# Moving the shifted-row statistics on VectorE and the shift transfers in the DMA queue

## The edit

In the DMA queue, `shift_tokens(2K-1)` now stands ahead of `move_values(2K+1)`, and `shift_tokens(2K)` ahead of `move_values(2K+2)`; both moves stood ahead of both shifts. In the loop on VectorE, `statistics(K-3)` goes from its place between two steps of the norms' inversion to a place eleven calls later, right ahead of `add_mlp(K-4)`. It acts on pairs 0 to 4; the statistics of pairs 5 to 7 stand behind the loop, and stay.

```diff
@@ sync @@
             for K in PAIRS:
+                shift_tokens(2 * K - 1)
                 move_values(2 * K + 1)
+                shift_tokens(2 * K)
                 move_values(2 * K + 2)
-                shift_tokens(2 * K - 1)
-                shift_tokens(2 * K)
@@ vector @@
                 invert_norms(2 * K - 2, 6)
-                statistics(K - 3)
                 invert_norms(2 * K - 2, 7)
                 sine_queries(2 * K - 1)
                 bias(2 * K - 3, 0)
...
                 scale_keys(2 * K - 2)
                 sine_keys(2 * K - 1)
                 sum_keys(2 * K - 1)
+                statistics(K - 3)
                 add_mlp(K - 4)
                 invert_norms(2 * K - 1, 0)
                 take_keys(2 * K - 2)
```

## The computation

```python
def shift_token(t):
    t1, t2 = jnp.split(t, 2, axis=-1)
    t2 = jnp.pad(t2, ((0, 0), (1, 0), (0, 0)))[:, :-1]
    return jnp.concatenate([t1, t2], axis=-1)

def _layer(x, wqkv, qs, ksc, wo, lg, lb, w1, b1, w2, b2):
    ...
    o = local_attention(q, k, v)
    o = o.transpose(0, 2, 1, 3).reshape(b, n, INNER)
    x = x + o @ wo
    h = shift_token(x)
    mu = h.mean(-1, keepdims=True)
    var = h.var(-1, keepdims=True)
    h = (h - mu) / jnp.sqrt(var + 1e-05) * lg + lb
    h = h @ w1 + b1
    a, g = jnp.split(h, 2, axis=-1)
    h = a * jax.nn.gelu(g, approximate=False)
    x = x + h @ w2 + b2
    return x
```

## The kernel as it stood

| | |
|---|---|
| time, median of 3 runs | 461.93 us (461.92 to 463.41) |
| span of the profiled execution, slowest core | 459.9 us (cores: 455.3 to 459.9) |
| TensorE, matmuls busy | 410.5 us (89%) |
| VectorE busy | 355.0 us (77%) |
| ScalarE busy | 304.5 us (66%) |
| GpSimd busy | 160.1 us (35%), nearly all after 230 us |
| chain that ended last: "DMA w_XH<-H" | 2% of the span |

### One profiled run, no edit

One profiled execution on the slowest core, in us unless ns is written; L12 is line 12 of the kernel. 1 busy time (PEld: TensorE's weight loads), 2 busy tenths in 40 slices (PEclk: granted clock), 3 DMA queues, 4 the chain that ended last, 5 costly groups with the idle time before them and its releaser, 6 DMA issues. The chain is left out here.

```text
span 459.9 us, 10022 instructions; the slowest of 8 cores (455.3 to 459.9 us)
## 1 busy us (share of the span) xinstructions
PE 410.5 (89%) x3245; PEld 287.3 (62%) x3245; DVE 355.0 (77%) x1227; ACT 304.5 (66%) x824; POOL 160.1 (35%) x157
## 2 busy tenths in 40 slices
PE   1999989999999999999997877959898999799786
PEld 0356556666666676556574655747776777676675
DVE  4476678777777766688834998978999999789864
ACT  2577677666766856687631265857988889687741
POOL 0920024000000000000001577875878787569620
PEclk9999999999999999999999997988999999799999
DMA  7211222111101101111000011111010202010101
GB/s 207 67 45 37 79 61 61 29 41 45 35 28 47 47 15 33 47 46 48 25 0 25 21 27 24 31 30 31 19 29 21 54 8 55 5 42 9 25 17 36
DMA packets 21747, 17.83 MB, mean 39 GB/s; under 512 B 11028, under 2 KB 16064, under 8 KB 21696
## 3 DMA queue, kind: packets, MB, share of 16 engines
q1 hardware_dynamic: 21696, 17.19, 14.1%
HBM read 11.94 MB, written 0.59 MB: 27 GB/s over the span
## 5 line engine op out<-in xcount | busy, mean ns | idle before, releaser
L584 DVE CUSTOM_DVE_ANT_0 biased<-sc_ps,dist 128x512 f32<-128x512 f32 x128 | 83.8, 684 | 17.4 <-PE sc_ps L307 17.3
L495 ACT ACTIVATE prob<-biased,negmax 128x512 f32<-128x512 f32 x128 | 91.4, 719 | 2.8 <-DVE negmax L584 2.8
L525 ACT ACTIVATE PT<-pt_ps 128x512 f32<-128x512 f32 x64 | 37.9, 593 | 58.9 <-PE pt_ps L323 55.5
L323 PE MATMUL pt_ps<-ident,prob 128*128 128x128 f32 x512 | 68.5, 275 | 2.2 <-DVE PT L632 1.3
L323 PEld LDWEIGHTS pt_ps<-ident,prob 128*128 128x128 f32 x512 | 58.1, 140 | 15.0 <-issue 4.7
L632 DVE COPY PT<-pt_ps 128x512 f32<-128x512 f32 x64 | 44.1, 689 | 27.0 <-PE pt_ps L323 25.1
L954 POOL MEMSET w_kT<- 128x512 f32 x1 | 0.5, 527 | 177.6 <-POOLq L188 177.6
L1464 ACT ACTIVATE w_prob<-w_biased,w_negmax 128x128 f32<-128x128 f32 x128 | 49.8, 397 | 17.0 <-DVE w_negmax L1603 17.0
L344 PE MATMUL o_ps<-PT,V 128*64 128x512 f32 x256 | 59.9, 601 | 1.2 <-DVE PT L632 0.8
L1009 POOL TENSOR_TENSOR w_prob<-w_prob,w_rinv 128x512 f32<-128x512 f32 x32 | 36.3, 1133 | 38.3 <-DVE w_rinv L1612 38.3
L344 PEld LDWEIGHTS o_ps<-PT,V 128*64 128x64 f32 x256 | 16.4, 136 | 32.5 <-issue 21.0
(11 more groups left out here) (211 smaller groups left out, 988.2 us busy)
## 6 DMA issues: line engine op xcount, KB each, us to landing
Rs<-r_rows SPq DMA_DIRECT2D x32, 128.0 KB, 2.9
w_V_even<-w_V SPq DMA_DIRECT2D x28, 128.0 KB, 2.3
r_rows<-rinvT SPq DMA_DIRECT2D x64, 1.0 KB
l_rope<-in_c_rope_dram SPq DMA_DIRECT2D x2, 512.0 KB, 4.0
xnT<-in_L_ffn_wqkv_dram SPq DMA_DIRECT2D x3, 256.0 KB, 3.4
spare_third<-in_L_ffn_wqkv_dram SPq DMA_DIRECT2D x3, 256.0 KB, 3.3
l_w<-in_L_ffn_w_dram SPq DMA_DIRECT2D x2, 341.0 KB
X<-in_x_dram SPq DMA_DIRECT2D x2, 256.0 KB, 3.3
```

Source lines behind the costliest of these rows:

```text
L323: ins = nc.tensor.transpose(pt_ps[:, h, q * P:(q + 1) * P], prob[:, g % 2, NT * h + q, k * P:(k + 1) * P], ident[:])
L495: nc.scalar.activation(prob[:, g % 2, i, :], biased[:, n % BIASED, :], ACT.Exp, bias=negmax[:, n % 16:n % 16 + 1], scale=-1.0, accum_out=s ...
L525: nc.scalar.activation(PT[:, 0, n % PTN, :], pt_ps[:, 0, :], ACT.Copy).then_inc(pt_copied[0], 1)
L584: nc.vector.tensor_tensor_reduce(out=biased[:, n % BIASED, :], in0=sc_ps[:, n % SC_BANKS, :], in1=dist[:, c:c + S], scale=slope(head), sca ...
```

## Timing with the edit

Faster: a run takes 0.76% less time than it did.

The changed kernel takes 457.74 us, the kernel before, run beside it, 461.06 us (medians of 8 runs each). The ratio is 0.9924, with a 95% interval of 0.9897 to 0.9950: faster by 0.76%, about 3.5 us. The ratio leaves out three disturbed runs (one before and two after, 486.8 to 496.5 us), which the medians still hold.

A forecast was written before the change was run, and what follows sets the result against it. VectorE, TensorE and GpSimd hand work to one another, none busy throughout; VectorE's waits lie on the path setting the end. Waits of 1.96 + 1.43 us plus 1 us for statistics made 4.4, 3.5 kept: 458.4 us, range 455.3 to 462.2.

The forecast's parts named there:

- The wait of pair 0, 1.96 us: VectorE stands still 1.96 us for the shifted rows ahead of pair 0's statistics; the change takes this off whole.
- the rows would land 1.5 us earlier: In the DMA queue, issuing the shifts first makes the shifted rows land about 1.5 us earlier.
- two moves: Ahead of the first shift, the DMA queue waited for the value rows and issued two moves, so it left at 299.69 us.
- The wait of pair 4, 1.43 us: VectorE stands still 1.43 us for the shifted rows ahead of pair 4's statistics; the change takes this off whole.
- The statistics' place, 0.2 us gained in each of five pairs: Statistics leave the stretch ahead of the inversion's last step, returning ahead of the keys' copy: 0.2 us a pair, 1 in all.
- the prediction's rival: On VectorE, moved statistics delay the copy of the keys by 0.75 us in each of five pairs; slower by over 0.5%: 0.10.
- The price of the statistics themselves: On VectorE, a pair's statistics take 0.75 us, as 0.49 and 0.25 us overlapping a little.
- The loss to GpSimd and TensorE, 0.9 us kept back: In the stack, GpSimd and TensorE are close behind, so some of the 4.4 us is lost and 3.5 us kept.
- The later move of value rows: Each turn's second value move is delayed by most of a turn; rows still land some microseconds ahead of the mix.
- The strongest way to the other side, 465.6 us: After the inversion GpSimd or TensorE bounds; removed waits give nothing, statistics cost 3.7 us; slower by over 0.5%: 0.10.

## Looking back

### Why the prediction was right, and where its steps were not

The prediction was 458.4 us, 3.5 us under the kernel before; measured were 457.74 us and a ratio of 0.9924, which is about 3.5 us. The total holds, and so does its main term; the others miss in both directions, and that their misses cancel is luck.

**The main cause.** In the kernel before, VectorE reached the statistics of the first pair of rows some 2 us before the shifted rows had landed, on every core (1.91 to 2.56 us), and the next step of the norms' inversion, which GpSimd waits for, stood behind them. With the statistics moved for that pair alone, and the queue as before, the kernel has the gain of the whole change: a ratio of 0.9916 (0.9881 to 0.9952) against 0.9924 (0.9897 to 0.9950).

**The wait of pair 0, 1.96 us: right, but only a part.** The prediction read it on core 0, the slowest, and took it off whole. On core 2, where it was 2.18 us, the stretch across it shortened by 2.16 us. That the rows would land 1.5 us earlier was a little low: with the queue's order changed alone, they were there 3.81 us after the addition in place of 5.78. What held the first shift back was the wait for the value rows and one move of two transfers, not two moves. The prediction missed what stands behind the wait, a term that it put at nothing. TensorE has little to do during the wait, and its granted clock then fell from full (2.4 GHz) to a mean of 0.61 and 0.54 in two stretches of 4 us, that is for the most part to its lower level of 1.2 GHz. When idle matmuls held the clock at 1.00 and the wait was left in place, the half turn behind the wait took 12.56 us in place of 14.63. The change gets 1.17 us of these 2.07 us, since on core 2 its clock still falls, but for a shorter time (13.46 us); on three cores on which it stayed at 1.00 there, the same half turn took 12.62 to 12.65 us. The Trainium skill says in "TensorE: Matmul & The Clock Gate", Part 1 (The HAM clock gate), that a clock gate passes half or all of the pulses of 2.4 GHz by how busy the engine has lately been. The trace agrees: from 305 to 309 us TensorE was busy for 1.1 of 4 us, and from 309 us on the clock was at 0.50.

**The wait of pair 4, 1.43 us: on the wrong scale.** It is no property of every core: six of the eight cores did not show it before, and their gain has no such term. In that execution it appeared where the issue of a value transfer ahead of the shifts took long, on core 0 1.98 us in place of 0.6 us, and on core 3 1.56 us. On core 0 it cost more than its length: the turn's half across it took 10.00 us in place of 8.63 on core 2, and the next one, with a clock of 0.50 in one stretch of 4 us, 15.64 in place of 12.90. From the first to the last scaling of the queries core 0 gains 6.96 us by the change and core 3 4.96 us, the other six 2.6 to 4.2 us. Core 0 was the slowest of that execution, at 459.9 us. As the metric is the slowest core, this may be why the time gained somewhat more than the 3.05 us of core 2's turns; no run isolates it. In the traces of the changed kernel, and of the kernels with one half of the change, this wait is on no core.

**The statistics' place, 0.2 us gained in each of five pairs: wrong.** With the shifts issued first and the statistics left in their old place, the turn of a pair takes 21.33 us; with the statistics moved as well it takes 21.52 us. The half turn ahead of the inversion gains 0.47 us (8.42 to 7.95), but the other half loses 0.66 us (12.91 to 13.57). In that other half GpSimd's scaling of the probabilities waits 1.11 us for VectorE in place of 0.45. So the prediction's rival, that the statistics come back ahead of the copy of the keys and delay what stands behind, is what happens in each turn, at 0.19 us in place of 0.75. Against the kernel before, whose turns of pairs 1 to 3 took 21.54, 21.34 and 21.55 us, the 21.52, 21.50 and 21.53 us after gain nothing. The price of the statistics themselves was read about right: 0.49 and 0.25 us do not overlap in the rows, and take 0.77 us with the gap between them.

**The loss to GpSimd and TensorE, 0.9 us kept back: right in kind.** After the change, the scaling of the queries across the wait of pair 0 follows GpSimd's own rotation without a gap and waits no longer for VectorE. When the queue's order was changed alone, the statistics in front cost only 0.17 us in that half turn, and GpSimd waited 0.15 us.

**The later move of value rows: right.** The prediction reckoned that the second value move of each turn, issued most of a turn later, would still land some microseconds ahead of the mix that reads it. On core 2 the move of unit 10 went out at 366.47 us before, 27.7 us ahead of its mix at 394.17 us, and at 382.55 us after, 9.4 us ahead of its mix at 391.90 us. Its second transfer followed at 383.18 us, and such transfers landed 2.2 to 3.8 us after their issue there, so, as an estimate from these figures, 4.9 us or more were left. The mix waits for no transfer in the trace after.

**The strongest way to the other side, 465.6 us:** that GpSimd or TensorE is the bound right after the inversion, so that the removed waits give nothing while the statistics delay the copy of the keys. It did not come about, because its condition fails: the removed wait of pair 0 was not hidden behind GpSimd, and the half turn across it shortened by 2.16 us on core 2.

The two halves of the change do the same job. With the queue's order alone the ratio was 0.995 (0.992 to 0.998), with the statistics alone 0.9927 (0.9887 to 0.9967), and with both 0.9924: the times do not tell them apart, and in the traces core 2 gains 3.27, 3.03 and 3.05 us.

### What to carry to other kernels

When a wait for a transfer stands in a list that is worked in order, count the steps up to which the data are not needed: here either issuing the transfer ahead of others that nobody needs yet, or asking for it later, removed the wait (2.18 us to 0.21 us, and to none), and doing both gained nothing more. Compare turns and not sums: on core 2, one turn of eight held the whole gain. VectorE's list has no MLP work yet in that turn, which may be why it came early there; no run tests that. And where TensorE is starved by such a wait, look at the granted clock behind it: here the slow matmuls cost 2.07 us, about as much as the wait of 2.18 us. The Trainium skill has the first of these as a rule in "DMA: Bandwidth & Descriptors", Rules for kernel authors: issue the DMA early and wait on its semaphore late. The trace agrees: with the statistics 5.3 us behind the inversion's last step in place of ahead of it, none of the wait was left.

### What the runs showed of the hardware that was not expected

- The granted clock fell although TensorE had work between two short gaps. In the kernel before, core 2, the longest gaps around the fall at about 309 us were 2.06 and 2.54 us, with four transposes between them:

```profile
307.52 0.66 PE L1142 MATMUL w_q_ps<-ident,w_q_raw 128*128 128x128 f32 x4 [2.06 <-POOL w_q_raw L1002]
310.72 1.09 PE L1155 MATMUL w_k_ps<-ident,w_k_raw 128*128 128x128 f32 x4 [2.54 <-DVE w_k_sin L1622]
...
314.09 1.86 PE L1172 MATMUL w_s_ps<-w_kT,w_qT 64*64 64x128 f32 x32
```

  The group of 32 score matmuls (L1172) took 1.86 us here; with the clock held up by idle matmuls, the same group took 1.10 us.

- When the clock falls differs between cores that run the same program. After the change, the second half of pair 0's turn took 13.46 to 13.59 us on five cores and 12.62 to 12.65 us on three; on those three the half turn ahead of pair 0's turn had been the slow one (14.67 to 14.69 us, in place of 13.26 on core 2). Core 0 had both, 14.67 and 13.59 us.

- The issue of a value transfer from the queue took 0.46 to 0.60 us in the rows of core 2, but ahead of pair 4 one took 1.98 and 1.56 us on cores 0 and 3 of the kernel before, and 1.51, 1.91 and 1.56 us on cores 3, 4 and 7 with the statistics moved for pair 0 alone. On these five the wait of pair 4 was there (1.05 to 1.43 us). A long issue is not the only way to that wait: with the idle matmuls, in the queue's order of before, cores 0, 3 and 6 waited 1.05 to 1.11 us for pair 4, and no value transfer ahead of the shift took over 0.60 us there. Nor do the shifts always escape by standing first: on core 7 of the changed kernel a value transfer behind the last shift of pair 5 took 1.38 us, and VectorE still waited 0.54 us for that pair's rows. Why some transfers take so long stays open.
